# Moving elementwise work of the attention from GpSimd to VectorE, with the image mask as an additive constant

**Trace summary.** The page is one execution under the profiler, slowest core; times in us unless marked ns, Lnnn a source line. Parts: engine busy times, 40 slices in busy tenths (PEclk is TensorE's granted clock), DMA queues, the critical chain, the costliest instruction groups (busy, mean ns, idle before and its releaser), DMA issues.

```text
span 120.7 us, 3427 instructions
## 1 busy us (share of the span) xinstructions
PE 99.9 (83%) x1333; PEld 81.0 (67%) x1333; DVE 67.5 (56%) x196; ACT 38.7 (32%) x89; POOL 38.2 (32%) x61
## 2 busy tenths in 40 slices
PE   6897978989595898988999999999993995599600
PEld 2564855678365798755999978969782984588400
DVE  0010876479999967847846899707443516044420
ACT  0031446679652341474054440420602201120000
POOL 5000485902993496300021020411305101400541
PEclk9999999999999999999999999999999999999975
DMA  3999499999999999999700000489999994100000
GB/s 66 359 333 399 95 417 429 434 434 434 429 434 413 387 271 389 434 434 423 299 16 8 0 5 0 105 353 390 411 337 420 361 415 195 39 3 5 5 32 28
DMA packets 6248, 31.52 MB, mean 261 GB/s; under 512 B 1600, under 2 KB 2899, under 8 KB 4693
## 3 DMA queue, kind: packets, MB, share of 16 engines
q1 hardware_dynamic: 4084, 28.62, 60.5%
q10 hardware_dynamic: 1856, 2.11, 4.9%
q0 software_dynamic: 288, 0.53, 1.1%
HBM read 30.73 MB, written 0.79 MB: 261 GB/s over the span
## 4 chain that ended last, share of the span: by engine, by line
issue 33%; PE 18%; POOL 14%; DVE 13%; ACT 7%; DMA 7%; ACTq 3%; POOLq 2%; DVEq 0%
DMA slots<-uv_wT_d 7%; PE bank L919 6%; POOL rstd L488 5%; PE bank L746 4%; PE bank L892 3%; POOL w_room L536 3%; POOL out L547 3%; DVE att L1081 3%; ACTq L588 2%; DVE uT L1000 2%; ACT uT L609 1%; POOL w_room L495 1%; POOLq L572 1%; ACT rotary L635 1%; ACT rotary L630 1%
## 5 line engine op out<-in xcount | busy, mean ns | idle before, releaser
L919 PE MATMUL bank<-xc,slots 128*64 128x64 f32 x768 | 24.0, 222 | 5.0 <-DMA slots<-expert_w_d 2.9
L919 PEld LDWEIGHTS bank<-xc,slots 128*64 128x64 f32 x768 | 23.5, 138 | 5.9 <-issue 5.2
L488 POOL TENSOR_TENSOR rstd<-vare,minus_half 128x1 f32<-128x1 f32 x14 | 8.5, 609 | 42.9 <-DVE vare L995 42.7
L950 PE MATMUL bank<-slots,v 128*64 128x256 f32 x192 | 21.8, 381 | 0.0
L687 ACT ACTIVATE v<-v 128x256 f32<-128x256 f32 x24 | 9.2, 417 | 30.0 <-DVE v L1204 30.0
L950 PEld LDWEIGHTS bank<-slots,v 128*64 128x64 f32 x192 | 14.7, 137 | 4.9
L746 PE MATMUL bank<-w_room 128*128 128x512 f32 x54 | 13.6, 399 | 1.1 <-DVE w_room L1039 0.7
L714 PE MATMUL bank<-slots 128*128 128x256 f32 x48 | 11.6, 388 | 1.0 <-DMA slots<-patchesT_d 0.7
L746 PEld LDWEIGHTS bank<-w_room 128*128 128x128 f32 x54 | 9.7, 188 | 3.8 <-issue 1.6
L714 PEld LDWEIGHTS bank<-slots 128*128 128x128 f32 x48 | 8.6, 190 | 3.9 <-DMA slots<-patchesT_d 1.5
L1228 DVE SCALAR_TENSOR_TENSOR rotary<-bank,wt,rotary 128x256 f32<-128x256 f32 x6 | 2.9, 483 | 11.6 <-PE bank L950 11.6
(11 more groups left out here) (130 smaller groups left out, 143.6 us busy)
## 6 DMA issues: line engine op xcount, KB each, us to landing
slots<-expert_w_d SPq DMA_DIRECT2D x12, 2048.0 KB, 16.3
slots<-patchesT_d SPq DMA_DIRECT2D x6, 256.0 KB, 6.2
slots<-embed_wT_d ACTq DMA_DIRECT2D x6, 128.0 KB, 4.6
slots<-uv_wT_d ACTq DMA_DIRECT2D x1, 640.0 KB, 7.9
slots<-uv_wT_d SPq DMA_DIRECT2D x1, 512.0 KB, 4.0
slots<-o_wT_d SPq DMA_DIRECT2D x1, 512.0 KB, 4.6
rotary<-expert_b_d SPq DMA_DIRECT2D x2, 256.0 KB, 11.2
rows<-param_rows_d ACTq DMA_DIRECT2D x1, 384.0 KB, 8.2
```

The source lines that it names most:

```text
L488: pool.tensor_tensor(rstd[:, i:i + 1], vare[:, i:i + 1], minus_half[:, :], ALU.pow)\
L919: mm = pe.matmul(hid_bank(n, c // 4)[at:at + P // 2, c % 4 * CHUNK:(c % 4 + 1) * CHUNK], w1(n % SLOTS)[:, k, c * P + at:c * P + at + P // ...
L950: mm = pe.matmul(yc_bank(p)[side(n), :], hid[:, p % 2, c, side(n)], w2((2 * p + n) % SLOTS)[:, c, :], start=(c == 0), stop=(c == DK - 1))
```

**Timings so far.**

| What | Before |
|---|---|
| median of 3 runs (lowest, highest) | 122.87 us (122.63, 125.16) |
| profiled execution: time, span | 122.46 us, 120.7 us |
| mean granted TensorE clock, share of full | 0.982 |
| busy: PE, DVE, ACT, POOL | 99.9, 67.5, 38.7, 38.2 us |
| DMA moved | 31.52 MB, mean 261 GB/s |
| DVE fused op on 128x256 (L1228, PSUM and SBUF in), mean of one | 483 ns |
| DVE product on 128x512 (L1061), two in a row | 1.28 us |
| DVE lower part on 128x512 (L1005), two in a row | 1.29 us |
| DVE sine product on 128x512 (L1065), one | 1.25 us |
| DVE pause before the lower part of the last normalised tile (L1039) | 1.57 us, until 23.78 us |
| first projection (L746 from L828), start | 42.33 us |
| first expert product (L919), start | 61.33 us |

**Task.**

```python
h = einsum(patches, W) + b + pos_emb                  # 32 images of 16 tokens, 256 wide
xn = (h - mu) / sqrt(var + 1e-5) * ln_w + ln_b
uv = silu(xn @ uv_w.T + uv_b)
u, v, base = uv[..., :512], uv[..., 512:1024], uv[..., 1024:]
base = rope(base[:, :, None, :] * gamma + beta)       # x1*cos - x2*sin, x2*cos + x1*sin
q, k = base[:, :, 0, :], base[:, :, 1, :]
qk = einsum('bis,bjs->bij', q, k)                     # within one image of 16 tokens
bias = w[j - i + 127]
kernel = square(relu(qk / sqrt(128) + bias))
out = u * einsum('bij,bje->bie', kernel, v)
attn = out @ o_w.T + o_b + h                          # the caller adds h once more
h = layernorm(h + attn)
# then: argmax of a softmax gate over 8 experts, relu(x @ w1 + b1) @ w2 + b2 of the chosen
# expert times its probability, added to h, and a last layernorm
```

**Patch.** The residual start becomes one fused VectorE instruction (h times 2 plus o_b) instead of two on GpSimd. The first sine product, the lower part of the output weights (in two halves) and the lower part of the first gated tile move to VectorE, at the places in its order that the diff shows. The mask becomes a constant of 0 within an image and -1e30 outside; GpSimd adds it once to the position bias, and the clip and the square become one VectorE instruction, max(x, 0) times x, so that the step with the mask goes. On ScalarE the upper part of the u weights comes one place earlier. GpSimd keeps the rsqrts, three lower parts of the gated tiles and its early subtractions.

```diff
--- before.py
+++ after.py
@@ -60,6 +60,7 @@
 RESULTS = 4
 OWNER = 2 * N
 WARMUP = 7
+OUTSIDE = -1e30
 WCOLS = HK * DFF + DK * H
 
 
@@ -73,7 +74,7 @@
 
 CONSTS = {}
 _at = 0
-for _name, _n in (("ident", P), ("block", P), ("cos", TOK), ("sin", TOK), ("rev", EXP), ("token", TILES), ("sum_parts", 2), ("pair_owner", PAIRS)):
+for _name, _n in (("ident", P), ("outside", P), ("cos", TOK), ("sin", TOK), ("rev", EXP), ("token", TILES), ("sum_parts", 2), ("pair_owner", PAIRS)):
     CONSTS[_name] = (_at, _n)
     _at += _n
 NCONSTS = _at
@@ -97,7 +98,7 @@
 
     put("ident", np.eye(P))
     i = np.arange(P)
-    put("block", i[:, None] // TOK == i[None, :] // TOK)
+    put("outside", np.where(i[:, None] // TOK == i[None, :] // TOK, 0.0, OUTSIDE))
     half = S // 2
     inv = (10000.0 ** (np.arange(half) / half)).astype(np.float32)
     angle = (np.arange(TOK, dtype=np.float32)[None, :] * inv[:, None]).astype(np.float32)
@@ -288,13 +289,11 @@
         affine_d = sem("affine_d")
         rope_a = sem("rope_a")
         rope_b = sem("rope_b")
-        rope_p = sem("rope_p")
         qk_ready = sem("qk_ready")
         u_done = sem("u_done")
         u_ready = sem("u_ready")
         score_done = sem("score_done")
         biased = sem("biased")
-        clipped = sem("clipped")
         att_ready = sem("att_ready")
         av_done = sem("av_done")
         gated = sem("gated")
@@ -333,6 +332,8 @@
         uv_lo_p = sem("uv_lo_p")
         wo_hi = sem("wo_hi")
         wo_lo = sem("wo_lo")
+        bias_ready = sem("bias_ready")
+        gated_lo_d = sem("gated_lo_d")
         gated_hi = sem("gated_hi")
         gated_lo = sem("gated_lo")
         xnT_hi_ready = sem("xnT_hi_ready")
@@ -435,7 +436,7 @@
             for n in range(2):
                 sp.dma_start(b2[side(n), 0:PAIRS, :].rearrange("p e h -> p (e h)"), b2_d[n].partition_broadcast(CHUNK))\
                     .then_inc(in_b2, 16)
-            sp.wait_ge(wo_lo, 1)
+            sp.wait_ge(wo_lo, 2)
             sp.dma_start(slots[:, 5, :], expw[5]).then_inc(in_w[5], 16)
             sp.wait_ge(u_done, EK)
             sp.dma_start(slots[:, 6, :], expw[6]).then_inc(in_w[6], 16)
@@ -504,33 +505,16 @@
             rsqrt(2)
             lower_xnT(1)
             rsqrt(3)
-            def start_z(t):
-
-                pool.wait_ge(h_ready, t + 1)
-                pool.tensor_tensor(z[:, t, :], h[:, t, :], h[:, t, :], ALU.add).then_inc(z0_ready, 1)
-                pool.wait_ge(z0_ready, 2 * t + 1)
-                pool.tensor_tensor(z[:, t, :], z[:, t, :], o_b, ALU.add).then_inc(z0_ready, 1)
-
-            pool.wait_ge(in_rows, 16)
-            start_z(0)
-            start_z(1)
             pool.wait_ge(in_const, 16)
-            pool.wait_ge(affine_a, 1)
-            pool.tensor_tensor(by_image(qk_sw[:, 0, :]), by_image(qk_sw[:, 0, :]), over_images("sin"), ALU.mult)\
-                .then_inc(rope_p, 1)
-            start_z(2)
-            start_z(3)
+            pool.wait_ge(in_bias, 16)
+            pool.tensor_tensor(rel_bias[:, :], rel_bias[:, :], con("outside"), ALU.add).then_inc(bias_ready, 1)
 
             pool.memset(xs[:, :, N:], 0.0).then_inc(zeroed, 1)
-            pool.wait_ge(wo_hi, 1)
-            pool.wait_ge(in_ow, 16)
-            pool.tensor_tensor(wo_parts[:, 1, :, :], w_o, wo_parts[:, 0, :, :].bitcast(F32), ALU.subtract)\
-                .then_inc(wo_lo, 1)
-            pool.wait_ge(z0_ready, 2 * TILES)
+            pool.wait_ge(z0_ready, TILES)
             pool.wait_ge(vpre_ready, TILES)
             pool.memset(slot_rows[:, N:], float(2 * EXP * OWNER)).then_inc(zeroed, 1)
 
-            for t in range(TILES):
+            for t in range(1, TILES):
 
                 pool.wait_ge(gated_hi, t + 1)
                 pool.tensor_tensor(u_parts[:, 1, :, tile(t)], uT[:, :, tile(t)], u_parts[:, 0, :, tile(t)].bitcast(F32),
@@ -620,8 +604,8 @@
             xnT_copy(0)
             xnT_copy(1)
             xnT_copy(2)
+            upper_uv(slice(0, E_DIM), in_u)
             xnT_copy(3)
-            upper_uv(slice(0, E_DIM), in_u)
             act.wait_ge(in_ow, 16)
             act.activation(wo_parts[:, 0, :, :], w_o, ACT.Copy).then_inc(wo_hi, 1)
             act.wait_ge(base_done, 1)
@@ -643,7 +627,7 @@
             v_silu(1)
             u_silu(0)
             u_silu(1)
-            act.wait_ge(z0_ready, 2 * TILES)
+            act.wait_ge(z0_ready, TILES)
             u_silu(2)
             v_silu(2)
             v_silu(3)
@@ -823,8 +807,11 @@
 
             def project(t):
                 pe.wait_ge(gated_hi, t + 1)
-                pe.wait_ge(gated_lo, t + 1)
-                pe.wait_ge(wo_lo, 1)
+                if t:
+                    pe.wait_ge(gated_lo, t)
+                else:
+                    pe.wait_ge(gated_lo_d, 1)
+                pe.wait_ge(wo_lo, 2)
                 products(o_bank(t), [(u_parts[:, a, m, tile(t)], wo_parts[:, b, m, :])
                                      for m in range(EK) for a, b in PASSES]).then_inc(o_done, 1)
 
@@ -1034,19 +1021,32 @@
             norm1(2)
             moments1(3)
             norm1(3)
-            for t in (2, 3):
+
+            def lower_xnT(t):
                 dve.wait_ge(xnT_hi_ready, t + 1)
                 dve.tensor_tensor(xnT_lo[:, :, tile(t)], xnT[:, :, tile(t)], xnT_hi[:, :, tile(t)].bitcast(F32),
                                   ALU.subtract).then_inc(xnT_lo_d, 1)
 
+            def start_z(t):
+
+                dve.scalar_tensor_tensor(out=z[:, t, :], in0=h[:, t, :], scalar=2.0, in1=o_b, op0=ALU.mult,
+                                         op1=ALU.add).then_inc(z0_ready, 1)
+
             def add_v_b(t):
                 dve.wait_ge(v_done, t + 1)
                 dve.tensor_tensor(v[:, t, :], v_bank(t), v_b, ALU.add).then_inc(vpre_ready, 1)
 
+            lower_xnT(2)
+            dve.wait_ge(h_ready, TILES)
             dve.wait_ge(in_rows, 16)
+            start_z(0)
+            start_z(1)
+            add_v_b(0)
+            lower_xnT(3)
+            start_z(2)
             lower_uv(1, 0, slice(0, E_DIM), in_u)
             lower_uv(1, 1, slice(0, E_DIM), in_u)
-            add_v_b(0)
+            add_v_b(1)
 
             dve.wait_ge(in_const, 16)
             dve.wait_ge(in_cols, 16)
@@ -1060,28 +1060,27 @@
                 dve.wait_ge(affine_d, j + 1)
                 dve.tensor_tensor(by_image(qk[:, j, :]), by_image(qk[:, j, :]), over_images("cos"), ALU.mult)\
                     .then_inc(rope_a, 1)
-            add_v_b(1)
-            dve.wait_ge(affine_a, 2)
-            dve.tensor_tensor(by_image(qk_sw[:, 1, :]), by_image(qk_sw[:, 1, :]), over_images("sin"), ALU.mult)\
-                .then_inc(rope_b, 1)
+            for j in range(2):
+                dve.wait_ge(affine_a, j + 1)
+                dve.tensor_tensor(by_image(qk_sw[:, j, :]), by_image(qk_sw[:, j, :]), over_images("sin"), ALU.mult)\
+                    .then_inc(rope_b, 1)
             for j in range(2):
                 dve.wait_ge(rope_a, j + 1)
-                dve.wait_ge(rope_b if j else rope_p, 1)
+                dve.wait_ge(rope_b, j + 1)
                 dve.tensor_tensor(qk[:, j, :], qk[:, j, :], qk_sw[:, j, :], ALU.add).then_inc(qk_ready, 1)
             add_v_b(2)
             add_v_b(3)
+            start_z(3)
 
             def attention(t):
 
-                dve.wait_ge(in_bias, 16)
+                dve.wait_ge(bias_ready, 1)
                 dve.wait_ge(score_done, 2 * (t // 2) + 2)
                 dve.scalar_tensor_tensor(out=att[:, t, :], in0=score_bank(t), scalar=1.0 / float(np.sqrt(S)),
                                          in1=rel_bias[:, :], op0=ALU.mult, op1=ALU.add).then_inc(biased, 1)
                 dve.wait_ge(biased, t + 1)
-                dve.scalar_tensor_tensor(out=att[:, t, :], in0=att[:, t, :], scalar=0.0, in1=con("block"),
-                                         op0=ALU.max, op1=ALU.mult).then_inc(clipped, 1)
-                dve.wait_ge(clipped, t + 1)
-                dve.tensor_tensor(att[:, t, :], att[:, t, :], att[:, t, :], ALU.mult).then_inc(att_ready, 1)
+                dve.scalar_tensor_tensor(out=att[:, t, :], in0=att[:, t, :], scalar=0.0, in1=att[:, t, :],
+                                         op0=ALU.max, op1=ALU.mult).then_inc(att_ready, 1)
 
             def gate_u(t):
                 dve.wait_ge(av_done, t + 1)
@@ -1091,7 +1090,7 @@
 
             def residual(t):
                 dve.wait_ge(o_done, t + 1)
-                dve.wait_ge(z0_ready, 2 * (t + 1))
+                dve.wait_ge(z0_ready, t + 1)
                 dve.tensor_tensor(z[:, t, :], z[:, t, :], o_bank(t), ALU.add).then_inc(z_ready, 1)
                 dve.wait_ge(z_ready, t + 1)
                 first_moments(TILES + t, z[:, t, :])
@@ -1104,11 +1103,23 @@
                 dve.tensor_tensor(h2_lo[:, t, :], h2[:, t, :], h2_hi[:, t, :].bitcast(F32), ALU.subtract)\
                     .then_inc(split_lo, 1)
 
+            def lower_wo(half):
```

(11 more changed lines are left out.)

**Outcome.** The kernel now needs 3.2% less time.

| What | Before | After |
|---|---|---|
| executions, us | 122.63, 122.82, 122.87, 123.72, 125.16 | 118.58, 119.48, 120.73, 120.87, 124.77 |
| ratio, 95% interval | 1 | 0.968 [0.961, 0.976] |
| the same, repeated beside 19 executions of the kernel before | 1 | 0.974 [0.957, 0.991] |
| profiled execution: time, span | 122.46, 120.7 us | 124.77, 123.1 us |
| busy: DVE, POOL | 67.5, 38.2 us | 66.6, 26.4 us |

The kernel became faster by 2.4 to 3.9%; the repeated measurement is wider, 0.9 to 4.3%.

What follows compares the result with a forecast made beforehand. Between 24 and 49 us it took a chain through VectorE, ScalarE and GpSimd feeding TensorE to bound the kernel. With rstd of the second norm 2.0 us earlier, 122.9 - 2.0 = 120.9 us, range 119.7 to 122.4.

Steps and rivals of the forecast that it cites:

- The gain passes whole through routing and experts: From about 53 us on, routing and experts have fixed lengths, so a gain ahead of them should reach the end whole.
- Scores near 31.9 instead of 33.4: Start of the attention scores on TensorE: forecast near 31.9 us instead of 33.4 us.
- Not all reaches the end, the three gated parts on GpSimd set it: Before the second norm: GpSimd's three successive gated parts, 3.80 us in all, precede its first rstd and limit the gain.
- Half of the new work falls in pauses: Of near 4.5 us added to VectorE, half falls in pauses; two residual starts fit into a 1.57 us pause.
- First projection near 39, three parts from 40.2, so 2.0 us: Projection near 39 us instead of 42.3, gated parts from 40.2 instead of 42.4; second norm's rstd about 2.0 us earlier.
- GpSimd's shorter tail gives 1.3 back: In the slower case, GpSimd's shorter tail returns 1.3 us against VectorE's 4.5 us of new work less 1.2 of masks.
- the case in which the change makes the kernel slower: Long VectorE steps were not GpSimd's doing and stay long: 124.9 us; slower by over 2% was given 0.04.

**Why the prediction was right in its direction and too small in size.**

**The main cause.** The gain came from VectorE no longer being held beside GpSimd. Before, a clip on 128x128 took 2.47 us while GpSimd's 2.38 us subtraction ran, and 0.29 us otherwise; two sums took 2.23 us beside it and 1.28 us after. Put into the changed kernel, a GpSimd subtraction whose result nothing computes with stretched the clip from 0.29 to 2.38 us and the stretch from the first norm's last rsqrt to the first expert product from 37.73 to 39.72 us, where the kernel before had 40.73. With the output weights' lower part given back to GpSimd, and VectorE relieved of 1.36 us, that stretch was 38.78 us: the lighter VectorE came out later.

The Trainium skill, "SBUF — State Buffer", section "Who interferes with whom", states that a VectorE instruction with two SBUF inputs contends with a GpSimd instruction that reads SBUF, that the port pair they share is an exclusive lock, and that issue order decides which of them blocks. The traces agree: the clip has two SBUF inputs and ended 0.15 us behind the added subtraction, begun 0.16 us ahead of it; a VectorE product with one operand in PSUM took its usual 0.69 us in the middle of 5.03 us of GpSimd work; and with the order turned round it was GpSimd that took longer: a gated part begun 0.29 us into a VectorE subtraction took 1.52 us where the next took 1.30. The 0.22 us more are less than the 0.40 us that the subtraction still had in the record, so that GpSimd waits for all of it is not shown.

**What each part gave.** Of 40.73 us, the fused mask alone took 0.94 off. Giving back the residual starts and the sine product added 1.87 us to the 37.73 (of that, 0.53 was a wait for the bias constant that this order made), giving back the output weights added 1.05, giving back the first gated part took 0.68 off. The sum 0.94 + 1.87 + 1.05 - 0.68 is 3.18 us, or 2.65 without the wait for the constant, against 3.00 measured, so the parts nearly add. Two moves in the change were never run alone: ScalarE makes the upper part of the u weights one place earlier, and VectorE adds the first two biases of v earlier. The time from the fourth rsqrt to the first rotary instruction on VectorE, which holds the first of these moves, went from 6.50 to 6.34 us; the second bias addition left the place which the first sine product took.

**"The gain passes whole through routing and experts": right.** Three us at rstd of the second norm (25.54 to 22.58 us behind the first norm's rsqrt) were 3.00 us at the first expert product. Behind it the kernel before had 59.4 us and a second profile of the kernel after 59.2.

**"Scores near 31.9 instead of 33.4": right.** In the time from the rsqrt this is 11.3 against 12.84, and 11.16 was measured.

**"Not all reaches the end, the three gated parts on GpSimd set it": right.** The first projection came 4.13 us earlier, the parts and rstd 2.96.

**"Half of the new work falls in pauses": right.** Of about 4.3 us of new work on VectorE, 2.20 us stood between the scores and the second gate. The rest stood where VectorE had time. Behind the second residual start it still waited 0.39 us for ScalarE, and behind the third 0.49 us, and with residual starts and sine product given back it waited 0.67 us for ScalarE's second copy where the product had stood.

**"First projection near 39, three parts from 40.2, so 2.0 us": this term was mis-sized.** Rstd of the second norm came 2.96 us earlier. In both kernels the three parts on GpSimd begin 1.42 us behind the start of the second gate (VectorE's product of u with the attention's output, for the second tile), so it is VectorE's way to this gate that sets them. The rows of before, then of after:

```profile
40.95 1.28 POOL L536 TENSOR_TENSOR w_room<-uT,w_room 128x512 fp32r<-128x512 f32 x1 [3.72 <-ACT w_room L655]
40.98 2.08 DVE L1089 TENSOR_TENSOR uT<-uT,bank 128x512 f32<-128x512 f32 x3
...
42.40 3.80 POOL L536 TENSOR_TENSOR w_room<-uT,w_room 128x512 fp32r<-128x512 f32 x3 [0.17 <-ACT w_room L655]
```

```profile
41.33 1.88 DVE L1088 TENSOR_TENSOR uT<-uT,bank 128x512 f32<-128x512 f32 x3
...
42.75 3.77 POOL L520 TENSOR_TENSOR w_room<-uT,w_room 128x512 fp32r<-128x512 f32 x3 [5.99 <-ACT w_room L639]
```

Up to the scores this way became 1.68 us shorter, where the prediction had 1.5. From the scores to the second gate it went from 7.54 to 6.26 us, 1.28 less. Read from start to start, that is 2.19 us at the clip and 1.28 at four mask steps (0.32 each), less 2.20 us of new work: 0.34 for a residual start, 0.65 and 0.61 for the halves of the output weights, 0.60 for the gated part. The prediction priced the same terms by durations, at 2.2, 1.2 and 0.48 + 3 x 0.65 = 2.43 us, which leaves 0.97. Durations are too long for this: an instruction that doesn't wait for its predecessor starts before that one has ended, here 0.60 to 0.65 us behind the start of one of 0.68 or 0.69 us (38.34, 38.99, 39.59 in the profile after). The residual start was priced at 0.48 us from an instruction with an operand in PSUM, and took 0.41.

So the prediction's own prices make 1.5 + 0.97, about 2.5 us, and it took 2.0. Of the missing 1.0 us about half lies in the sizes of the steps; the other half has no term in the prediction. It even has the parts start 2.2 us earlier and rstd only 2.0.

With 3.0 us in place of 2.0 the sum is 119.9 us. The ratio of 0.968 puts the time at 119.0, below the range given, with an interval from 118.0 to 119.9. Between 119.9 and 119.0 no profile shows a cause, and this stays open. Scatter is the likelier reading: in the four variants of the kernel after, the shorter middle stretch alone would give ratios of 0.992, 0.984, 0.991 and 0.970, and 0.993, 0.982, 0.992 and 0.970 were measured; for the fused mask alone it was 0.992 against 0.988.

**"GpSimd's shorter tail gives 1.3 back", said of the case in which the change makes the kernel slower: wrong.** GpSimd stood idle for 5.99 us ahead of the remaining three parts. In the kernel before, too, the first part ended at 42.23 us and the second was released at 42.40 by ScalarE. Taking the first away shortened nothing and delayed VectorE's gates: with it back on GpSimd the stretch was 37.05 us.

**What to carry to other kernels.**

Read a long VectorE step on small tiles against another of the same shape: if it ends with a GpSimd instruction that it doesn't depend on, GpSimd's work is paid for by VectorE, and moving it over can cost less than it did beside it (here 1.36 us of work on VectorE against a hold of 2.1). Such a hold counts as busy time: VectorE was busy for 67.5 us before and for 66.6 after, although some 4.3 us of work had moved to it and only about 1.2 us of mask steps had gone. Move only what overlaps with VectorE steps whose operands are all in SBUF; work that falls into a pause of GpSimd, or beside VectorE steps that read PSUM, was free where it was in this kernel. When a row of independent VectorE instructions is priced, take the distance from start to start out of the trace, and follow the terms to the one instruction that releases the next engine.

**What the runs showed of the hardware that was not expected.**

The first eight embedding matmuls, the same in all kernels here, took 1.99 us in the profile before and 3.78 us in the two profiles of the kernel after, and the fourth rsqrt came 3.0 to 3.3 us later. The rows of before and of the profiled execution of after:

```profile
4.40 1.99 PE L714 MATMUL bank<-slots 128*128 128x256 f32 x8 [0.33 <-DMA slots<-embed_wT_d]
```

```profile
4.79 3.78 PE L698 MATMUL bank<-slots 128*128 128x256 f32 x8 [0.57 <-DMA slots<-embed_wT_d]
```

In the three profiles with 3.78 us (two of after, one with residual starts and sine given back) TensorE had stood idle 0.53 to 0.57 us between the warm-up matmuls and these, waiting for the first weights; in the four with 1.99 to 2.04 us it was 0.26 to 0.39 us; one with 0.18 us took 2.89. The change is not what brings it about, as three kernels with its early part took 1.99 to 2.04 us. The granted clock is recorded as 1.00, which is 2.4 GHz, in both stretches, although the same matmuls took nearly twice as long in one of them. The Trainium skill, "TensorE: Matmul & The Clock Gate", Part 1, gives two clock levels, 1.2 and 2.4 GHz, and reports that the recorded clock events can be unreliable; the ratio 3.78 / 1.99 = 1.9 fits two such levels. Whether the idle time is the cause was not tested. A reader who compares two profiles of this kernel should line them up behind the embedding first.
